# Third expert stage: the clamp of the ELU on GpSimd instead of ScalarE, experts on rows of their own sign

## The diff under test

In the third expert stage ScalarE now stops after the exponential of h, with the sign as it is. GpSimd makes min(exp, 1) - 1 of the expert's 128x512 exponentials in place, from and to SBUF. VectorE then takes the larger of h + b and that. The up products read the normed rows from the padded tile `xpad`, which the convolutions read already, and write PSUM in the matching view. The negated copies of the rows (ScalarE), the biases and the gates (VectorE) are gone. VectorE and the PSUM bank wait for GpSimd where they waited for ScalarE.

```diff
-                if kind(x) == 2:
-                    last = mm(up(x, f), w_(x, f), xneg[:, :])
+                if k == 2:
+                    last = mm(bt(up(x, f)), w_(x, f), window(xpad, PAD))
...
-                    last = A.activation(dst[:, f * 128:(f + 1) * 128], up(x, f), func, bias=W(name, 4 * e + f, 4 * e + f + 1),
-                                        scale=-1.0 if k == 2 else 1.0)
-                if k == 2:
-                    o.step(last)
-                    last = A.activation(exp_slot(x), exp_slot(x), ACT.Relu, bias=one[:, 0:1], scale=-1.0)
+                    last = A.activation(dst[:, f * 128:(f + 1) * 128], up(x, f), func, bias=W(name, 4 * e + f, 4 * e + f + 1))
...
-            dve.wait_ge(*done("ffn_act", x + 1))
+            if k == 1:
+                dve.wait_ge(*done("ffn_act", x + 1))
+            else:
+                dve.wait_ge(*done("f2_below", e + 1))
...
-                    last = V.scalar_tensor_tensor(out=hid_slot(x)[:, at], in0=up(x, f), scalar=nb2[:, 4 * e + f:4 * e + f + 1],
-                                                  in1=exp_slot(x)[:, at], op0=ALU.add, op1=ALU.min)
+                    last = V.scalar_tensor_tensor(out=hid_slot(x)[:, at], in0=up(x, f), scalar=W("f2_b1", 4 * e + f, 4 * e + f + 1),
+                                                  in1=exp_slot(x)[:, at], op0=ALU.add, op1=ALU.max)
...
-            g = gneg if kind(x) == 2 else gate
-            o.tell_step(V.scalar_tensor_tensor(out=sink, in0=result(x), scalar=g[:, e:e + 1], in1=sink,
+            o.tell_step(V.scalar_tensor_tensor(out=sink, in0=result(x), scalar=gate[:, e:e + 1], in1=sink,
...
+        def f2_pool(pool, o):
+            for x in range(FIRST[2], FIRST[3]):
+                pool.wait_ge(*done("ffn_act", x + 1))
+                o.tell(Q.tensor_scalar(exp_slot(x), exp_slot(x), 1.0, -1.0, ALU.min, ALU.add), "f2_below")
...
-            pe.wait_ge(*done("f2_xneg"))
...
-            o.tell(A.activation(xneg[:, :], bank(7, 0, 128), ACT.Copy, scale=-1.0), "f2_xneg")
...
-            o.step(V.tensor_scalar(nb2[:, :], W("f2_b1"), -1.0, None, ALU.mult))
...
-            o.step(V.tensor_scalar(gneg[:, :], gate[:, 0:10], -1.0, None, ALU.mult))
...
             a2_pool(pool, o)
+            f2_pool(pool, o)
             a3_pool(pool, o)
```

More of the change, by code:

```diff
@@ L731, in act_unit @@
                 for f in range(4):
-                    last = A.activation(dst[:, f * 128:(f + 1) * 128], up(x, f), func, bias=W(name, 4 * e + f, 4 * e + f + 1),
-                                        scale=-1.0 if k == 2 else 1.0)
-                if k == 2:
-                    o.step(last)
-                    last = A.activation(exp_slot(x), exp_slot(x), ACT.Relu, bias=one[:, 0:1], scale=-1.0)
+                    last = A.activation(dst[:, f * 128:(f + 1) * 128], up(x, f), func, bias=W(name, 4 * e + f, 4 * e + f + 1))
             o.tell(last, "ffn_act")
-        xneg = sb("xneg", [128, P])
-        nb2 = sb("nb2", [128, 40])
-        gneg = sb("gneg", [128, 10])
         def dve_unit(dve, o, x):
```

## The computation

```python
logits = conv(gelu(conv(xt, rc_w1) + rc_b1), rc_w2) + rc_b2      # 10 columns a row
gates = softmax of the two largest logits, at their places
h = jnp.einsum('nd,edh->enh', x2, e_w1) + e_b1[:, None, :]
h = jax.nn.elu(h)                                                # h > 0: h, else exp(h) - 1
eo = jnp.einsum('enh,ehd->end', h, e_w2) + e_b2[:, None, :]
y = jnp.einsum('end,ne->nd', eo, gates)
z = x + y + conv1d_same(silu(conv1d_same(xt, sh_w1) + sh_b1), sh_w2)
out = layernorm(z) * ln_g + ln_b
```

## Baseline

| quantity | value |
|---|---|
| median of 3 runs | 366.75 us |
| profiled execution | 364.81 us |
| its span, slowest core | 363.0 us (all cores 357.2 to 363.0) |
| PE busy | 293.3 us (81%) |
| DVE busy | 217.9 us (60%) |
| ACT busy | 148.3 us (41%) |
| POOL busy | 16.6 us (5%), 37 instructions |
| from the stage's transposed rows to its last down product | 250.5 to 283.7 us |

### Profiler output for the unedited kernel

How to read it: one execution, slowest core, us unless ns; L and a number is a source line. 1 busy time by engine, 2 the same in 40 slices (tenths; PEclk the granted TensorE clock), 3 DMA queues, 4 the chain that set the end, 5 groups by cost and what they waited for, 6 DMA issues and landing times.

```text
span 363.0 us, 5614 instructions; the slowest of 8 cores (357.2 to 363.0 us)
## 1 busy us (share of the span) xinstructions
PE 293.3 (81%) x2105; PEld 203.8 (56%) x2105; DVE 217.9 (60%) x468; ACT 148.3 (41%) x414; POOL 16.6 (5%) x37
## 2 busy tenths in 40 slices
PE   0444757887695798898988889999998898989997
PEld 0000023222231224558986788498987867979997
DVE  0355778878976886435777744953786665236121
ACT  2000002520441251335735436925687274437563
POOL 2000000000000000003000130240000000000000
PEclk9968689899899899899999999999999999999999
DMA  7999999999999999990992175000047600003981
GB/s 183 332 343 333 349 335 347 339 316 340 341 346 332 348 330 320 332 328 24 324 343 103 43 227 209 0 2 0 2 152 225 207 0 2 0 0 85 291 278 54
DMA packets 16301, 76.81 MB, mean 212 GB/s; under 512 B 1809, under 2 KB 2321, under 8 KB 15378
## 3 DMA queue, kind: packets, MB, share of 16 engines
q1 hardware_dynamic: 16274, 76.45, 63.7%
HBM read 76.38 MB, written 0.07 MB: 211 GB/s over the span
## 4 chain that ended last, share of the span: by engine, by line
PE 50%; DMA 27%; DVE 14%; ACT 4%; issue 2%; SPq 2%; DVEq 0%; ACTq 0%
PE banks L180 49%; DMA big<-tok_w 23%; DVE big L259 5%; DMA wslot<-ffn 4%; SPq L225 2%; ACT weights L487 1%; DVE stat L298 1%; DVE hid L750 0%; PE banks L328 0%; DVE big L1340 0%; DVE hN L825 0%; DVE xN L306 0%; DVE xT L311 0%; ACT hid L725 0%; DVE stat L299 0%
## 5 line engine op out<-in xcount | busy, mean ns | idle before, releaser
L259 DVE TENSOR_TENSOR big<-big,weights 128x1536 f32<-128x1536 f32 (+1 forms) x54 | 90.8, 1697 | 40.0 <-DMA big<-tok_w 39.3
L180 PE MATMUL banks<-big,side 128*32 128x512 f32 (+1 forms) x330 | 66.1, 686 | 49.0 <-DVE big L259 48.9
L180 PE MATMUL banks<-weights 128*128 128x128 f32 (+6 forms) x538 | 72.1, 361 | 3.2 <-ACT weights L487 2.7
L180 PEld LDWEIGHTS banks<-weights 128*128 128x128 f32 (+2 forms) x538 | 50.2, 168 | 31.2 <-issue 26.3
L180 PEld LDWEIGHTS banks<-big,side 128*32 128x32 f32 x330 | 10.6, 116 | 83.8 <-DVE big L259 68.8
L180 PE MATMUL banks<-wslot,hid 128*128 128x128 f32 x324 | 42.8, 276 | 0.9 <-DVE zN L764 0.5
L180 PEld LDWEIGHTS banks<-wslot,hid 128*128 128x128 f32 x324 | 39.3, 192 | 1.4 <-DVE hid L750 0.6
L180 PE MATMUL banks<-xT,wslot 128*128 128x128 f32 x280 | 37.6, 279 | 2.4 <-DMA wslot<-ffn 1.0
L180 PEld LDWEIGHTS banks<-xT,wslot 128*128 128x128 f32 x280 | 33.8, 192 | 4.1 <-issue 1.4
L180 PE MATMUL banks<-big 128*128 128x128 f32 (+4 forms) x166 | 28.0, 327 | 2.1 <-DVE big L1775 0.7
L462 ACT ACTIVATE weights<-banks 128x512 f32<-128x512 f32 x4 | 2.4, 597 | 59.1 <-PE banks L180 59.1
(11 more groups left out here) (354 smaller groups left out, 318.5 us busy)
## 6 DMA issues: line engine op xcount, KB each, us to landing
big<-tok_w SPq DMA_DIRECT2D x51, 768.0 KB, 15.4
wslot<-ffn SPq DMA_DIRECT2D x36, 512.0 KB, 5.0
weights<-pack SPq DMA_DIRECT2D x3, 1193.5 KB, 21.1
wslot<-ffn SPq DMA_DIRECT2D x9, 384.0 KB, 6.9
weights<-pack SPq DMA_DIRECT2D x1, 2310.5 KB, 12.5
weights<-tok_m SPq DMA_DIRECT2D x1, 1728.0 KB, 15.9
weights<-pack SPq DMA_DIRECT2D x1, 1194.0 KB, 8.3
weights<-pack SPq DMA_DIRECT2D x1, 1116.0 KB, 12.8
```

Source lines behind the costliest of these rows:

```text
L180: return nc.tensor.matmul(o, l, r, start=start, stop=stop, skip_group_check=True, **kw)
L259: o.tell(V.tensor_tensor(w, w, m.unsqueeze(2).to_broadcast([128, n, ET, D]), ALU.mult), "tok_masked")
```

## Forecast, written ahead of the run

The prediction took TensorE as busy nearly without a gap, then in step with ScalarE at about 1.8 us an expert. Only the gates' negation counted: 366.75 - 0.2 = 366.5 us, range 365.2 to 368.0.

## Timing with the edit

Run time went up by 0.81%.

The change makes the kernel slower: 368.94 us median of 15 runs against 365.81 us of 15 runs of the kernel before, ratio 1.0081 (95% interval 1.0056 to 1.0105), which is 2.0 to 3.8 us. Here and in the experiments a few runs, in which some cores had a lower clock and took longer, count in the medians and not in the ratios, so the two do not always agree.

The account below looks back on a forecast made before the run.

Parts of the forecast that it names:

- GpSimd's clamp, estimated at 0.75 us: Third expert stage, per expert: GpSimd's clamp put between its 128x520 fill (533 ns) and two-input 128x512 operation (1272 ns).
- The latency of a unit stays about what it was: Chain from exponential to VectorE: the 722 ns clamp leaves ScalarE and reappears on GpSimd at an estimated 0.75 us.
- GpSimd's load is far below the expert's 1.8 us: Third expert stage: GpSimd's clamp, estimated at 0.75 us, takes far less than the 1.8 us per expert.
- a freer ScalarE buys nothing: Expert loop: 722 ns per expert, 7.2 us in all, leaves ScalarE, but TensorE's 16 instructions per expert stay.
- The 0.2 us to be gained from the gates' negation: Directly before VectorE's first sums: negation of 0.17 us and its step go, about 0.20 us; last weights' load starts earlier too.
- The way to slower that was named: SBUF hold-ups or a 1.2 us clamp: 0.3 us for each of ten units, 3 us, 368.5 us; over 1% slower 0.04.
- The rival form of it: GpSimd and VectorE hold each other up in SBUF, making units late: 0.3 us each, 3 us for ten; no separate chance.
- Less what the weight wait swallows: TensorE's 1.75 us wait for the last expert's weights would absorb part of the 3 us lost, leaving 368.5 us.

## Afterwards

### Why the prediction was wrong

The forecast was no change that can be seen, 366.5 us in a range of 365.2 to 368.0 us, with a chance of 0.04 for a kernel slower by over 1%.

The main cause of the measured outcome, a kernel 0.81% slower (368.94 against 365.81 us), is that GpSimd takes 1921 ns for the clamp of 128x512 exponentials, where ScalarE took 722 ns, and that VectorE, the PSUM banks and so TensorE wait for it. Put alone into the kernel before, GpSimd's clamp made it 0.70% slower (0.30 to 1.10%). With the clamp alone given back to ScalarE, all else changed, the kernel stood at 0.998 of the kernel before (0.9945 to 1.0014). Between these the loss follows the clamp's duration. The stage is the mean over the cores, and the ratios are to the kernel before. The third column is the end of the fourth expert's down product, counted like the stage from the start of the copy into the padded tile; it is the same on all eight cores within 0.03 us and was 21.37 us in the kernel before.

| what clamps | its duration | fourth down product | stage | kernel, ratio |
|---|---|---|---|---|
| GpSimd, 128 columns | 641 ns | 21.22 us | 33.8 us | 0.999 |
| ScalarE, 512 columns (rest of the change kept) | 722 ns | 21.17 us | 33.6 us | 0.998 |
| GpSimd, 256 columns | 1068 ns | 21.75 us | 34.1 us | 1.0024 |
| GpSimd, 512 columns, one operation | 1487 ns | 22.52 us | 35.2 us | 1.0067 |
| GpSimd, 512 columns, as in the change | 1921 ns | 23.77 us | 37.0 us | 1.0081 |

Point by point, with the words of the forecast in quotes:

- **The term that was mis-sized: GpSimd's clamp, estimated at 0.75 us.** It measured 1.92 us. The estimate was bounded by a fill of 128x520 (533 ns), which reads nothing and computes nothing, and a product of two 128x512 tensors (1272 ns), as if one input had to be cheaper than two. It is not: two arithmetic operations on one input cost more than one operation on two inputs. The true value lay outside both bounds. Even one operation on one input (1487 ns) lies outside.
- **"The latency of a unit stays about what it was": fell with that term.** It would have held: with 641 ns on GpSimd no loss was measured. The same handover at 1921 ns put 1.2 us more between each expert's exponentials and its hidden values.
- **"GpSimd's load is far below the expert's 1.8 us": wrong too, but no loss is shown for it.** Six clamps in a row take 11.34 us, 1.89 us each. On a core whose last weights came in time TensorE still worked with hardly a gap for 11.2 us beside them, up to the last down product. And a clamp of 1487 ns, which fits into 1.8 us, already brought most of the loss (0.67%). What is shown to cost is the longer link from exponentials to hidden values.
- **That a freer ScalarE buys nothing: right.** With its clamp gone ScalarE idled 11.2 us waiting for TensorE, where it had idled 4.7 us. That part of the change removed no wait of TensorE.
- **The 0.2 us to be gained from the gates' negation: right.** With ScalarE's clamp and everything else changed the fourth down product ended 21.17 us after the start of the stage, against 21.37 us before, on every core. In the time of that kernel it cannot be seen, as the cores of one run differ by over 1 us in the stage.
- **The way to slower that was named, a clamp of 1.2 us with 3 us lost: the right mechanism with wrong sizes.** 3 us were lost, but at 1.92 us; at 1.07 us the loss was 0.24%. Its sum, 0.3 us for each of ten experts, came near the measured time by luck: 2.40 of the 3.2 us were lost by the end of the fourth down product. Its low chance rested on the 0.75 us estimate.
- **The rival form of it, that the two engines hold each other up in SBUF: the smaller part.** GpSimd's ten instructions on an unrelated tile, awaited by nobody, left the kernel at 0.9976 (0.9942 to 1.0011) and the fourth down product 0.17 us later. Where somebody waits, the VectorE instructions that were held up lost 0.08, 0.19, 0.40 and, in the change, 2 x 0.37 us, with clamps of 641, 1068, 1487 and 1921 ns. The fourth down product was late by 0.05, 0.58, 1.35 and 2.60 us against the clamp on ScalarE.
- **"Less what the weight wait swallows": hardly anything.** The load of the last expert's weights is issued when the fourth down product is done, so it starts 2.40 us later, too. On the slowest cores TensorE's wait for it fell from 1.75 to 0.83 us, as the load took 4.45 in place of 5.28 us. But as a mean over the cores the time from the fourth down product to the last up product fell by only 0.14 us (4.53 to 4.39 us).

The Trainium skill, in "GPSIMD Engine Reference", opens by calling GpSimd the wrong choice for ordinary elementwise arithmetic, as VectorE is about twice as fast. This case agrees in direction: on 128x128 GpSimd's instruction of two operations took 641 ns, VectorE's tensor_scalar of one operation about 220 ns. Section 4.1 of that page of the Trainium skill calls GpSimd's one-input work roughly line rate, and section 3.1 names 769 ns for 512 elements as the best case of a tight loop. The clamp at 1921 ns (3.75 ns a column) and the single minimum at 1487 ns stand against taking either for such an instruction, and here the measurement decides.

### What to carry to other kernels

Moving an operation to an idle engine is free only if the operation is no link of a chain, or if the new engine does it in the old time; compare the two durations first, the relief of the old engine second. Take the duration from a row of the same form (inputs, operations, columns), and where there is none, do not bound it by forms that differ in the number of operations; a range from such rows has to be wide, and the forecast with it. That the moved work fits into the iteration's period on its new engine is not enough: a clamp of 1.49 us fits into 1.8 us, and the kernel still lost 0.67%.

### What the runs showed of the hardware that was not expected

- GpSimd's tensor_scalar in float32 with two operations took 641, 1068 and 1921 ns for 128, 256 and 512 columns: 3.33 ns a column (1280 ns / 384) on about 214 ns. With the minimum alone it took 1487 ns for 512 columns, so the added operation costs 0.85 ns a column (434 / 512). A product of two tensors of that size took 1272 ns in the kernel before.
- A VectorE tensor_scalar of 128x128 from SBUF to SBUF took 0.59 instead of 0.22 us where it began 0.10 us after such a GpSimd instruction, twice in the change and twice with the clamp alone, on all eight cores. In the middle of one (0.92 us after its start) it took 0.22 us.
- A VectorE addition of two 128x10 tables in SBUF that began 0.06 us after a GpSimd clamp took longer the longer that clamp was: 0.25, 0.36 and 0.57 us with clamps of 641, 1068 and 1487 ns, and 0.17 us where it met none.
- The Trainium skill, "GPSIMD Engine Reference", section 8, says that GpSimd contends in SBUF with VectorE instructions that run in a 2-port mode or have two SBUF inputs. The addition of the two tables has two SBUF inputs and agrees; no run here shows in which mode the 0.59 us instruction ran. The 0.22 us within the same GpSimd instruction shows that meeting it is not enough. What decides stays open, as does how much of the change's 3.2 us its two collisions are (at most 0.74 us).
